# A fused attention kernel: the fused convolution's z share made and drained early, g's products moved forward, and x loaded from two queues

## What was changed

The share of z in the last convolution is no longer the first matmul of each result bank. Its four products go to two PSUM banks behind the z stage, ScalarE drains them once with the bias into a new tile `f_share` (`fs`), and VectorE adds that to each result (`out` moves from ScalarE to VectorE). The weights of g and x's first quarter come as one transfer, and that and x's third quarter are issued by ScalarE ahead of its table load; the second and fourth quarters stay on the SP queue. The bias products of the head use the scores bank S3 and no longer `accum`, so that `g 0` need not wait for them, and the column of g's weights that makes u comes first instead of last. All four orders are changed: ScalarE drains A ahead of x's first split, there are 14 `warm` matmuls where there were 24, and the steps of g, s0, turn, pv and the rest are placed anew. The diff below leaves out the renamed parameters, the new semaphores' declarations, and the tables of step names.

```diff
@@ -26,34 +27,35 @@
 
 
 PE_ORDER = (
-    "warm 9, tb, A, warm 6, theta 0, warm 2, theta 1, warm 3, warm 2, ub, warm 2, theta 2, s0 0 0, g 0, s0 0 1, s0 0 2, "
-    "s0 0 3, theta 3, s0 1 0, s0 1 1, s0 1 2, s0 1 3, g 1, s0 2 0, s0 2 1, turn 0 0, s0 3 0, turn 0 1, g 2, s0 3 1, g 3, "
-    "turn 1 0, s0 4 0, turn 1 1, setup, s0 4 1, turn 2 0, pv0 0 0, pv0 0 1, turn 2 1, pv0 0 2, pv0 0 3, turn 3 0, s0 5 0, "
-    "turn 3 1, s0 5 1, s0 6 0, s0 6 1, turn 4 0, s0 7 0, s0 7 1, turn 4 1, yT 0, pv0 1 0, pv0 1 1, turn 5 0, pv0 1 2, "
-    "turn 5 1, z 0, pv0 1 3, turn 6 0, qk 0, pv0 2 0, turn 6 1, pv0 2 1, pv0 2 2, pv0 2 3, yT 1, turn 7 0, turn 7 1, yT "
-    "2, z 1, pw 6 0, pw 6 1, v 0, qk 1, z 2, pw 7 0, pw 7 1, qk 2, qkr, qk 3, z 3, v 1, s1 0 0, s1 1 0, s1 0 1, s1 1 1, v "
-    "2, s1 2 0, s1 2 1, rows 0, s1 3 0, v 3, ls 0 0, s1 3 1, ls 0 1, s1 4 0, ls 0 2, s1 4 1, ls 0 3, s1 5 0, rows 1, s1 5 "
-    "1, pv1 0 0 0, pv1 0 0 1, pv1 0 0 2, s1 6 0, s1 6 1, s1 7 0, s1 7 1, pv1 0 0 3, fo 0, pv1 0 1 0, pv1 0 1 1, pv1 0 1 "
-    "2, ls 1 0, ot 0 0, pv1 0 1 3, ls 1 1, ls 1 2, rows 2, ls 1 3, pv1 1 0 0, pv1 1 0 1, pv1 1 0 2, ls 2 0, ot 0 1, ls 2 "
-    "1, rows 3, pv1 1 0 3, pv1 1 1 0, ls 2 2, pv1 1 1 1, pv1 1 1 2, pv1 1 1 3, ls 2 3, fo 1, ls 3 0, ls 3 1, fo 2, ot 1 "
-    "0, ls 3 2, ot 1 1, pa 2 0, pa 2 1, pa 2 2, ls 3 3, fo 3, pa 2 3, pa 3 0, pa 3 1, pa 3 2, pa 3 3"
+    "warm 11, A, tb, warm 3, theta 0, ub, g 0, theta 1, theta 2, s0 0 0, g 1, s0 0 1, s0 "
+    "0 2, s0 0 3, s0 1 0, theta 3, s0 1 1, s0 1 2, s0 1 3, s0 2 0, s0 2 1, g 2, turn 0 0, turn 0 1, s0 3 0, s0 3 1, g 3, "
+    "turn 1 0, s0 4 0, turn 1 1, s0 4 1, setup, turn 2 0, pv0 0 0, pv0 0 1, turn 2 1, pv0 0 2, pv0 0 3, turn 3 0, s0 5 0, "
+    "s0 5 1, turn 3 1, s0 6 0, turn 4 0, s0 6 1, s0 7 0, turn 4 1, yT 0, pv0 1 0, s0 7 1, pv0 1 1, turn 5 0, z 0, turn 5 "
+    "1, pv0 1 2, pv0 1 3, turn 6 0, qk 0, pv0 2 0, pv0 2 1, turn 6 1, pv0 2 2, yT 1, turn 7 0, pv0 2 3, turn 7 1, z 1, yT "
+    "2, pw 6 0, pw 6 1, z 2, qk 1, pw 7 0, pw 7 1, v 0, qk 2, qkr, qk 3, z 3, fo 0, s1 0 0, fo 1, s1 1 0, s1 0 1, v 1, s1 "
+    "1 1, v 2, fo 2, fo 3, s1 2 0, s1 2 1, v 3, rows 0, s1 3 0, ls 0 0, s1 3 1, ls 0 1, s1 4 0, ls 0 2, s1 4 1, ls 0 3, "
+    "s1 5 0, rows 1, s1 5 1, s1 6 0, pv1 0 0 0, s1 6 1, s1 7 0, pv1 0 0 1, pv1 0 0 2, s1 7 1, pv1 0 0 3, pv1 0 1 0, pv1 0 "
+    "1 1, pv1 0 1 2, ls 1 0, pv1 0 1 3, ot 0 0, ls 1 1, ls 1 2, ot 0 1, ls 1 3, rows 2, pv1 1 0 0, pv1 1 0 1, pv1 1 0 2, "
+    "rows 3, ls 2 0, ls 2 1, pv1 1 0 3, pv1 1 1 0, pv1 1 1 1, pv1 1 1 2, ls 2 2, pv1 1 1 3, ls 2 3, ls 3 0, pa 2 0, ls 3 "
+    "1, ls 3 2, ot 1 0, ot 1 1, pa 2 1, pa 2 2, pa 2 3, ls 3 3, pa 3 0, pa 3 1, pa 3 2, pa 3 3"
 )
 ACT_ORDER = (
-    "x 0, an, x 1, thh 0, x 2, thh 1, x 3, thh 2, gf 0, thh 3, exp0 0, gf 1, hi 0 0, exp0 1, hi 0 1, gf 2, gf 3, hi 1 0, "
-    "exp0 2, hi 1 1, hi 2 0, exp0 3, hi 2 1, exp0 4, hi 3 0, res, take 0, hi 3 1, exp0 5, hi 4 0, hi 4 1, exp0 6, hi 5 0, "
-    "hi 5 1, take 1, low 0, cp 6 0, exp0 7, take 2, cp 7 0, low 1, ye 6, low 2, low 3, vd 0, vd 1, vd 2, row 0, le 0 0, "
-    "le 0 1, le 0 2, le 0 3, row 1, sum 4, sum 5, log 2, sum 6, sum 7, le 1 0, le 1 1, le 1 2, log 3, row 2, le 1 3, le 2 "
-    "0, le 2 1, row 3, out 0, le 2 2, out 1, le 2 3, le 3 0, le 3 1, le 3 2, le 3 3, out 2, out 3"
+    "an, x 0, x 1, thh 0, x 2, gf 0, thh 1, x 3, thh 2, thh 3, exp0 0, gf 1, exp0 1, hi 0 0, hi 0 1, gf 2, gf 3, hi 1 0, "
+    "exp0 2, hi 1 1, exp0 3, hi 2 0, hi 2 1, exp0 4, hi 3 0, take 0, res, hi 3 1, hi 4 0, exp0 5, hi 4 1, exp0 6, hi 5 0, "
+    "hi 5 1, take 1, cp 6 0, low 0, exp0 7, cp 7 0, take 2, low 1, ye 6, vd 0, low 2, low 3, vd 1, fs 0, fs 1, vd 2, row "
+    "0, le 0 0, le 0 1, le 0 2, le 0 3, row 1, sum 4, sum 5, log 2, sum 6, sum 7, le 1 0, log 3, le 1 1, le 1 2, row 2, "
+    "le 1 3, row 3, le 2 0, le 2 1, le 2 2, le 2 3, le 3 0, le 3 1, le 3 2, le 3 3"
 )
 DVE_ORDER = (
-    "wu, hb 0, xl 0, xl 1, thl 0, xl 2, thl 1, hb 1, xl 3, gs, thl 2, u 0, max0 0, thl 3, max0 1, u 1, lo 0 0, max0 2, lo "
-    "0 1, u 2, u 3, lo 1 0, max0 3, lo 1 1, lo 2 0, max0 4, lo 2 1, setupd, lo 3 0, max0 5, lo 3 1, inv 0, max0 6, lo 4 "
-    "0, yp 0, lo 4 1, lo 5 0, zd 0, lo 5 1, max0 7, inv 1, k 0, cp 6 1, q 0, inv 2, yp 1, zd 1, cp 7 1, yp 2, inv 3, zd "
+    "hb 0, xl 0, wu, xl 1, thl 0, hb 1, xl 2, thl 1, xl 3, thl 2, u 0, max0 0, thl 3, max0 1, u 1, max0 2, lo 0 0, inv 0, "
+    "lo 0 1, u 2, u 3, lo 1 0, max0 3, lo 1 1, max0 4, lo 2 0, setupd, lo 2 1, gs, lo 3 0, max0 5, lo 3 1, max0 6, lo 4 "
+    "0, lo 4 1, yp 0, lo 5 0, zd 0, lo 5 1, max0 7, q 0, inv 1, k 0, cp 6 1, yp 1, cp 7 1, zd 1, inv 2, yp 2, inv 3, zd "
     "2, q 1, k 1, ye 7, q 2, k 2, k 3, zd 3, q 3, max1 0, max1 1, max1 2, vd 3, max1 3, max1 4, max1 5, max1 6, max1 7, "
-    "ev 0 0, ev 0 1, pl 2 0, ev 1 0, pl 2 1, pl 2 2, ev 1 1, pl 2 3, pl 3 0, pl 3 1, pl 3 2, pl 3 3"
+    "ev 0 0, ev 0 1, out 0, ev 1 0, pl 2 0, ev 1 1, pl 2 1, pl 2 2, pl 2 3, out 1, pl 3 0, pl 3 1, out 2, pl 3 2, pl 3 3, "
+    "out 3"
 )
 POOL_ORDER = (
-    "gs 0, wqk, gs 1, gs 2, gs 3, wz, res2, vp 0, vp 1, shift 2, vp 2, vp 3, shift 3, ph 2 0, ph 2 1, ph 2 2, ph 2 3, ph "
+    "gs 0, wqk, gs 1, gs 2, gs 3, wz, res2, vp 0, vp 1, shift 2, vp 2, shift 3, vp 3, ph 2 0, ph 2 1, ph 2 2, ph 2 3, ph "
     "3 0, ph 3 1, ph 3 2, ph 3 3"
 )
 
...
@@ -124,7 +125,9 @@
         wv = sb("wv", [P, P])
         f_bias = sb("f_bias", [P, 1])
 
-        x_raw = sb("x_raw", [P, N])
+        g_x = sb("g_x", [P, G_LEAD + 1 + P + N])
+        wu, wg = g_x[:, G_LEAD:G_LEAD + 1], g_x[:, G_LEAD:G_LEAD + 1 + P]
+        x_raw = g_x[:, G_LEAD + 1 + P:G_LEAD + 1 + P + N]
         x_hi, x_lo = sb("x_hi", [P, N], f32r), sb("x_lo", [P, N], f32r)
         theta_hi, theta_lo = sb("theta_hi", [P, N], f32r), sb("theta_lo", [P, N], f32r)
         u = sb("u", [P, KT])
...
@@ -149,6 +152,7 @@
         late_hi, late_lo = sb("late_hi", [P, 2, KT, PAIR], f32r), sb("late_lo", [P, 2, KT, PAIR], f32r)
         late_max, late_sum = sb("late_max", [P, KT]), sb("late_sum", [P, KT])
         log_sum, shift = sb("log_sum", [P, KT]), sb("shift", [P, KT])
+        f_share = sb("f_share", [P, N])
         late_inv = sb("late_inv", [P, KT])
         o_turned = sb("o_turned", [P, N])
         o_sb = sb("o_sb", [P, N])
...
@@ -210,6 +214,8 @@
             n = int(name[1])
             return scores[:, n // 2, half(n % 2)]
 
+        head_bank = bank("S3")[:, 0:2]
+
         def theta_bank(p):
             return trans[:, p % 2, 0:PAIR]
 
...
@@ -238,6 +244,9 @@
             if (b, c) in DVE_SPLITS:
                 return split_dve, DVE_SPLITS.index((b, c)) + 1
             return split_pool, POOL_SPLITS.index((b, c)) + 1
+
+        def f_bank(side):
+            return accum if side == 0 else misc
 
         def at_of(group):
             return GROUP_BANK.get(group, "M")
...
@@ -292,9 +301,8 @@
         @block.sync
         def _(sp):
             sp.dma_start(head[:, :], w_head).then_inc(head_loaded, 16)
-            for c, loaded in enumerate(x_loaded):
-                sp.dma_start(x_raw[:, pair(c)], x_blocks[c]).then_inc(loaded, 16)
-            sp.dma_start(wg[:, 0:P], w_g).then_inc(wg_loaded, 16)
+            for c in (1, 3):
+                sp.dma_start(x_raw[:, pair(c)], x_blocks[c - 1]).then_inc(x_loaded[c], 16)
             sp.dma_start(rest[:, :], w_rest).then_inc(rest_loaded, 16)
             sp.dma_start(gate[:, :], gates.partition_broadcast(P)).then_inc(small_loaded, 16)
             sp.dma_start(qk_b[:, :], qk_bias).then_inc(small_loaded, 16)
...
@@ -349,12 +357,11 @@
                     pe.wait_ge(g_full_ready, p - 1)
                     pe.wait_ge(u_ready, p - 1)
                 else:
-                    pe.wait_ge(wg_loaded, 16)
+                    pe.wait_ge(x_loaded[0], 16)
                     pe.wait_ge(wu_ready, 1)
-                    pe.wait_ge(head_bias_ready, 2)
                 pe.wait_ge(x_loaded[p], 16)
                 for i in range(2):
-                    last = nc.tensor.matmul(g_bank(p)[:, i, 0:P + 1], x_raw[:, tile(2 * p + i)], wg[:, :], start=True, stop=True)
+                    last = nc.tensor.matmul(g_bank(p)[:, i, 0:P + 1], x_raw[:, tile(2 * p + i)], wg, start=True, stop=True)
                 last.then_inc(g_made, 1)
 
             def s0(k, h):
...
@@ -363,6 +370,7 @@
                     pe.wait_ge(max_ready, k - 1)
                 pe.wait_ge(theta_ready, k // 2 + 1)
                 if k < 2:
+                    pe.wait_ge(head_bias_ready, 2)
                     pe.wait_ge(x_lo_ready, h + 1)
                     at, ends = pair(h), h == PAIRS - 1
                 else:
...
@@ -500,11 +508,9 @@
 
             def rows(b):
 
-                if b == 0:
-                    pe.wait_ge(accum_drained, LAST)
+                if b < 2:
+                    pe.wait_ge(f_shared, b + 1)
                     pe.wait_ge(ident_ready, 3)
-                elif b == 1:
-                    pe.wait_ge(*drained(users("M")[-1]))
                 elif b == 2:
```

(68 more changed lines are left out.)

## What the kernel has to compute

```python
def _L0_conv_ref(x, theta_w, theta_b, phi_w, phi_b, g_w, g_b, wz_w, wz_b, w):
    theta = _conv1x1(x, theta_w, theta_b).reshape(B, Ch, N)
    phi = _conv1x1(x, phi_w, phi_b).reshape(B, Ch, N)
    g = _conv1x1(x, g_w, g_b).reshape(B, Ch, N)
    scores = jnp.einsum('bcn,bcm->bnm', theta, phi)
    attn = jax.nn.softmax(scores, axis=-1)
    y = jnp.einsum('bnm,bcm->bnc', attn, g)
    y = y.reshape(B, Ch, H, W)
    z = (1.0 - w) * x + w * _conv1x1(y, wz_w, wz_b)
    return z

def _L1_conv_ref(x, Wq, bq, Wk, bk, Wv, bv, gamma, Wf, bf):
    q = jnp.einsum('oc,bcn->bon', Wq, xf) + bq[None, :, None]
    k = jnp.einsum('oc,bcn->bon', Wk, xf) + bk[None, :, None]
    v = jnp.einsum('oc,bcn->bon', Wv, xf) + bv[None, :, None]
    att = jnp.einsum('bdi,bdj->bij', q, k) / jnp.sqrt(jnp.asarray(d_k, x.dtype))
    att = jax.nn.softmax(att, axis=-1)
    out = jnp.einsum('bcj,bij->bci', v, att).reshape(b, c, h, w)
    out = gamma * out
    cat = jnp.concatenate([out, x], axis=1)
    return jnp.einsum('oc,bchw->bohw', Wf, cat) + bf[None, :, None, None]
```

## Where the time went without the edit

| what | value |
| --- | --- |
| time, median of 3 runs | 82.62 us (82.55 to 82.64) |
| profiled execution | 82.17 us, of which the slowest core's span is 80.3 us |
| spans of the 8 cores | 78.3 to 80.3 us |
| TensorE busy | 74.7 us (93% of the span) |
| VectorE busy | 50.1 us (62%) |
| ScalarE busy | 46.2 us (58%) |
| GpSimd busy | 24.8 us (31%) |
| chain that ended last, by engine | PE 86%, DVE 6%, issue 3%, ACT 1% |

### Its profile

One profiled execution on the slowest core, in us unless ns is written; L12 is line 12 of the kernel. 1 busy time (PEld: TensorE's weight loads), 2 busy tenths in 40 slices (PEclk: granted clock), 3 DMA queues, 4 the chain that ended last, 5 costly groups with the idle time before them and its releaser, 6 DMA issues.

```text
span 80.3 us, 1517 instructions; the slowest of 8 cores (78.3 to 80.3 us)
## 1 busy us (share of the span) xinstructions
PE 74.7 (93%) x512; PEld 68.5 (85%) x512; DVE 50.1 (62%) x100; ACT 46.2 (58%) x91; POOL 24.8 (31%) x55
## 2 busy tenths in 40 slices
PE   4999999999999999999999999589979999999960
PEld 4898999888999888999999987268969999999750
DVE  0025638667979497589535649989894208809930
ACT  4243345498789967847440435137999896087120
POOL 5940029416900091000000005400029246039700
PEclk9999999999999999999999999999999999999999
DMA  0986360000000000000000000000000001010101
GB/s 12 192 163 166 53 242 0 0 0 8 0 0 0 0 0 0 4 8 4 0 0 0 0 0 0 8 0 0 0 0 0 0 4 44 29 59 7 65 0 65
DMA packets 2167, 2.28 MB, mean 28 GB/s; under 512 B 496, under 2 KB 1904, under 8 KB 2160
## 3 DMA queue, kind: packets, MB, share of 16 engines
q1 hardware_dynamic: 2160, 2.19, 10.7%
HBM read 1.66 MB, written 0.52 MB: 27 GB/s over the span
## 4 chain that ended last, share of the span: by engine, by line
PE 86%; DVE 6%; issue 3%; ACT 1%; DVEq 0%
PE trans L383 9%; PE scores L319 7%; PE scores L313 5%; PE scores L311 5%; PE scores L312 5%; PE misc L544 4%; PE scores L407 4%; PE accum L544 4%; PE accum L397 4%; PE accum L398 4%; PE accum L396 4%; PE trans L532 3%; PE trans L345 3%; PE scores L497 2%; PE scores L570 2%
## 5 line engine op out<-in xcount | busy, mean ns | idle before, releaser
L730 DVE TENSOR_SCALAR_CACHE_REDUCE neg_scores<-scores,u 128x1024 f32<-128x1024 f32 x8 | 10.2, 1277 | 1.3 <-PE scores L313 1.3
L739 DVE TENSOR_TENSOR pt_lo<-trans,pt_hi 128x512 fp32r<-128x512 f32 x12 | 8.3, 689 | 4.3 <-ACT pt_hi L621 3.9
L805 DVE TENSOR_TENSOR late_lo<-pt,late_hi 128x512 fp32r<-128x512 f32 x8 | 7.3, 965 | 5.6 <-POOL late_hi L914 5.6
L613 ACT ACTIVATE probs<-neg_scores,neg_max 128x1024 f32<-128x1024 f32 x8 | 9.2, 1147 | 1.4 <-DVE neg_scores L730 1.3
L383 PE MATMUL trans<-ident,probs 128*128 128x128 f32 x64 | 9.4, 272 | 0.0
L621 ACT ACTIVATE pt_hi<-trans 128x512 fp32r<-128x512 f32 x12 | 7.1, 594 | 3.6 <-PE trans L383 3.4
L383 PEld LDWEIGHTS trans<-ident,probs 128*128 128x128 f32 x64 | 7.6, 140 | 0.9
L311 PE MATMUL scores<-x_hi,theta_hi 128*128 128x512 f32 (+1 forms) x20 | 8.1, 406 | 0.0
L319 PE MATMUL scores<-warm_ones 128*128 128x256 f32 x24 | 7.0, 451 | 1.0 <-DVE warm_ones L697 1.0
L914 POOL TENSOR_SCALAR late_hi<-pt 128x512 fp32r<-128x512 f32 x8 | 6.1, 778 | 4.9 <-ACT pt L674 4.9
L396 PE MATMUL accum<-pt_hi,g_hi 128*128 128x256 f32 x24 | 7.5, 314 | 0.0
(11 more groups left out here) (155 smaller groups left out, 187.7 us busy)
## 6 DMA issues: line engine op xcount, KB each, us to landing
x_raw<-x_blocks_dram SPq DMA_DIRECT2D x4, 128.0 KB, 3.9
residual<-x_image_dram SPq DMA_DIRECT2D x1, 512.0 KB, 6.5
out_dram<-o_sb SPq DMA_DIRECT2D x4, 128.0 KB, 1.7
rest<-w_rest_dram SPq DMA_DIRECT2D x1, 337.5 KB, 4.7
head<-w_head_dram SPq DMA_DIRECT2D x1, 129.0 KB, 2.6
wg<-w_g_dram SPq DMA_DIRECT2D x1, 64.0 KB, 4.4
g_bias_rows<-g_bias_dram SPq DMA_DIRECT2D x1, 64.0 KB, 5.7
gate<-gates_dram SPq DMA_DIRECT2D x1, 1.0 KB, 5.5
```

Source lines behind the costliest of these rows:

```text
L613: nc.scalar.activation(probs[:, k % 2, :], neg_scores[:, k % 2, :], ACT.Exp, scale=-1.0, bias=neg_max[:, k:k + 1], accum_out=row_sum[:, k: ...
L730: nc.vector.tensor_scalar(neg_scores[:, k % 2, :], scores[:, k % 2, :], u[:, k:k + 1], None, ALU.subtract, ALU.min, accum_out=neg_max[:, k ...
L739: nc.vector.tensor_tensor(pt_lo[at], trans[:, b, :].rearrange("p (n q) -> p n q", n=4), f(pt_hi[at]), ALU.subtract).then_inc(pt_lo_ready, 1)
```

## A guess before measuring

TensorE was taken to bound the kernel at both ends where the change acts. 82.6 less 1.6 (opening) and 1.3 (tail) gave 79.7 us; perhaps 0.2 from the middle made it 79.5, range 78.3 to 81.0.

## Timing with the edit

Faster: a run takes 2.4% less time than it did.

| what | before | after |
| --- | --- | --- |
| time, median (4 executions each) | 82.59 us (82.55 to 82.64) | 80.54 us (80.49 to 80.91) |
| ratio of the times | | 0.976, 95% interval 0.973 to 0.979 |
| spans of the 8 cores in the profiled execution | 78.3 to 80.3 us | 75.7 to 78.8 us |
| TensorE busy, slowest core | 74.7 us | 73.3 us |
| VectorE busy, slowest core | 50.1 us | 51.7 us |

What follows compares the result with a forecast made beforehand.

Steps and rivals of the forecast that it cites:

- 1.6 us from the opening: Start of the kernel: earlier theta 0, g 0 and scores and ten fillers fewer save 1.3 to 2.0 us, say 1.6.
- 1.3 from the tail: End of the kernel: four fused products leaving TensorE's tail give 1.7 us; VectorE, taking the outputs, then limits it to 1.3.
- 0.2 from the middle: Middle of the kernel: reordering is worth perhaps 0.2 us.
- can start about 0.7 us earlier: Opening: with g's weights and x's first and third quarters on a second queue and A first on ScalarE, theta 0 gains 0.7 us.
- Work moved ahead of 9.2 us counts for half: Opening: TensorE runs at its lower level until 2.4 GHz comes about 9.2 us, so work moved before then counts half.
- The slower ending that the prediction named: Opening: lower level some 4 us longer costs 2 us; tail: outputs delay VectorE's splits 1.8 us; 82.9 us, slower 0.04.

## Looking back

### Why the prediction had the direction right and both terms of its sum wrong

**Main cause of the outcome.** The change took the time from 82.59 to 80.54 us (ratio 0.976, 0.973 to 0.979). The gain is made in the tail, from the end of the last row maximum to the last drain: 17.4 us became 15.4 on every core. With only the steps behind the z stage changed, the time fell from 82.18 to 79.72 us (ratio 0.970, 0.959 to 0.981) and the mean span of a core by 2.1 us, more than the 1.3 us by which the whole change lowered it (1.5 on a second chip). What ate the difference are the two loads that ScalarE issues on a queue of its own. With all loads back on one queue and everything else of the change kept, the mean core span fell by another 1.7 us, from 77.8 to 76.1; and with the new loads alone put into the kernel before, it rose by 1.8 us and the time from 82.04 to 83.59 us.

**The forecast time.** 79.5 us was forecast, with a range of 78.3 to 81.0, and faster with a chance of 0.94. 80.54 lies in that range, and the direction was right, but the sum behind it, 1.6 us from the opening, 1.3 from the tail and 0.2 from the middle, was wrong in both of its large terms. The opening cost 1.2 us as a mean over the cores where 1.6 had been counted as gain, the tail gave 2.0 and the middle 0.4. That the forecast came within 1.0 us owes in part to luck: the tail's missing 0.7 us and the middle's 0.2 stood against the opening's error of 2.8, and the slowest core, which sets the time, lost only 0.8 us in its opening because it had been late before.

**Theta 0, the product of A with x's first quarter, "can start about 0.7 us earlier" on two queues: wrong, this step failed.** The forecast treated the second queue as a second path for the data. The head weights, which A needs and which are the first thing on the SP queue, shared the transfer engines with 192 KB that ScalarE issued at the same moment and 128 KB half a microsecond later: over the eight cores their 129 KB landed 2.1 to 2.7 us after their issue before, 2.9 to 4.1 us in the changed kernel and 2.1 to 3.0 us with all loads on one queue. A, the product of the head weights, started at 3.4 to 4.0 us before and 3.7 to 4.9 after. The Trainium skill, "DMA: Bandwidth & Descriptors", section "Issuing engines are not separate DMA queues", says that transfers issued by different engines run on the same 16 DMA engines and interleave, and that several issuers save only the issue time. These landing times agree. The first quarter of x gained nothing either: with g's weights in its transfer it landed at 3.9 to 5.0 us, where before it had landed at 3.3 to 3.7 on seven cores and at 4.9 on the eighth. What came earlier were g's weights (6.8 to 8.4 us before) and the later quarters of x (the third at 6.0 to 6.4 before, 4.6 to 6.3 after).

The 0.7 us were also read from the one core where they could be had. On the slowest core of before, x's first quarter landed at 4.94 us and its split held ScalarE, so that A was drained only at 5.28. On the other seven A was drained at 4.2 to 4.8, 0.8 us after it started and so no later than after the change. ScalarE of such a core before (L595 drains A):

```profile
4.23 0.28 ACT L595 ACTIVATE a_neg<-misc 128x128 f32<-128x128 f32 x1 [0.42 <-PE misc L325]
```

Theta 0 started at 5.3 us before, as a median of eight cores, at 6.2 after and at 5.1 with all loads on one queue: 0.2 us were to be had, not 0.7.

**"Work moved ahead of 9.2 us counts for half": right in kind, wrong in taking that moment as fixed.** The forecast read when TensorE changes to its upper level from the slowest core of before, and let it stay there. It is not fixed. After the change TensorE stood 1.1 us for the head weights on the slowest core, and its score products still took 0.21 us each at 11.0 us, 0.12 from 11.7 on (0.12 at 10.3 on the slowest core before). The first score product at the upper level came at 7.9 to 11.7 us over the eight cores, against 8.0 to 10.1 before. The first instruction of TensorE at that level, as the timelines show it by its length, came so:

| kernel | fillers | wait for the head weights | upper level from, median (range) |
| --- | --- | --- | --- |
| before | 24 | 0 to 0.2 us | 6.4 us (4.6 to 9.5) |
| new loads alone | 24 | 0.3 to 1.7 us | 9.0 us (7.6 to 11.7) |
| changed | 14 | 0 to 1.1 us | 10.2 us (5.7 to 11.2) |
| changed, one queue | 14 | 0 | 6.5 us (5.7 to 10.3) |
| changed, ten fillers more | 24 | 0 to 0.1 us | 5.8 us (4.3 to 7.1) |

So the forecast's 9.2 us was the slowest core's own, and the count of fillers alone did not delay the change: with one queue 14 served as well as 24, on all cores but one. Ten more fillers with the loads left as changed brought the first score product at the upper level to 8.0 to 9.2 us and took 1.0 us off the mean core span. So of the 1.7 us that the two queues cost, 1.0 is got back by keeping TensorE busy; that the rest is the later A itself is inferred by subtraction and not shown. The Trainium skill, "TensorE: Matmul & The Clock Gate", section "What's actually happening", says that the clock gate follows how busy TensorE has recently been; the run with the fillers agrees. The slower ending that the prediction named had two halves. Its first, fewer fillers and gaps keeping TensorE on its lower level for longer at some 2 us, came true by way of the gaps, with 1.0 us shown for it. Its second, outputs on VectorE eating the tail's gain, did not, and so the sign held.

**The new order of the opening: worth something once the loads are out of its way.** With one queue and the new orders, the first row maximum came at 9.9 to 10.3 us on seven of eight cores, against a median of 10.5 before: about 0.5 us. The mean core span was 0.9 us below that of the kernel with the tail's changes alone (76.1 against 77.0; the four executions of the latter lie between 76.5 and 77.5). That includes the middle of the kernel, where the stage from the first row maximum of block 1 to that of block 2 shrank by 0.4 us, for which 0.2 had been forecast. The 1.6 us counted for the opening were three times too much even then.

**"1.3 of the 1.7 us of the tail stay": too small; 2.0 us were measured.** The forecast counted the four fused products that leave TensorE's tail and set 0.4 us of loss on VectorE against them. It saw that ScalarE stood 2.93 us ahead of one output, and that this held up the next exponential, and put it at nothing in the sum. Moving that one output behind three exponentials, in the kernel before, shortened the tail from 17.4 to 16.7 us on every core and lowered the mean core span by 0.8 us (79.1 to 78.3); after it TensorE's own work was the bound, though VectorE's splits were over 2.0 us earlier. The remaining 1.3 us, from 16.7 to 15.4, belong by subtraction to the four products and the rest of the new tail, and that is what the forecast had counted for them; it was not measured with the products alone. The step that failed here is the term left out, ScalarE's wait. That VectorE takes over as the limit was right in part: its splits and outputs run without a gap from 68.84 to 75.44 us, and TensorE waits for it twice near the end, a quarter of a microsecond each time, while the rest of the chain there is TensorE's own work. The two outputs stretched VectorE's row by 0.34 us each, not 0.45, and counted from the end of the last row maximum the last split was over 2.0 us earlier than before (14.25 us against 16.24).

**What stays open.** Why single cores reach the upper level late without a wait was not settled. With one queue it was one of eight in three of four executions, and the one profiled came to it at 10.3 us with no gap on TensorE. In the changed kernel two of the three cores that hardly waited came to it at 9.9 and 10.5 us, and in the kernel before one without a gap at 9.5. So a wait makes a late change likely, and its absence does not rule it out. Nor was a run made with one queue and more fillers.

### What to carry to other kernels

Before moving a load to a second queue, look at which transfer the first useful instruction waits for: issue that one first and the others behind it on the same queue, because here a second queue brought later data forward at the expense of the first. Count what an idle TensorE costs in its opening twice, once as the wait and once as the later change to its upper level; fillers that reach to the landing of the slowest transfer gave 1.0 us here. Read such a term from several cores, since the slowest one may be late for a reason of its own. And where an engine that feeds the tail stands for microseconds in front of a step that nobody needs yet, price that wait by itself: moving the one step was worth 0.8 us here.

### What the runs showed of the hardware

- Two queues delayed the first transfer of the first: 129 KB landed 2.1 to 3.0 us after issue with all loads on one queue, and 2.9 to 4.3 us with 320 KB issued by ScalarE within the same half microsecond (four profiled executions of three kernels). The cores differ among each other by over a microsecond in this.
- TensorE's change to its upper level moved with what it had done before: in the changed kernel with 24 fillers and no gap the first score product at that level came at 8.0 to 9.2 us, with 14 fillers and a wait for the head weights up to 11.7 us. It scatters among cores that did the same: in the kernel before, with 24 fillers and hardly a gap, that product came at 8.0 to 10.1 us. The last core to get there sets the time of the chip: one of eight being late is 1.6 us (77.8 us against 75.7 to 76.2 for the others).
